# Earlier key stacking, per-sample order at the end of the experts, and interleaved ternary scaling in a two-layer attention and expert kernel

### Which function is being tuned?

```
x = x + conv_attention(ctx, ctx, norm(x))          # long convolution of k*v with a kernel per head
x = x + experts(norm(x))                           # 16 routed (top 2) and 2 shared, all of them run on every token
x = x + masked_attention(norm(x), ctx, mask)       # 16 heads of 8 channels
x = x + ternary_ffn(norm(x))

def masked_attention(target, source, mask):        # b c t
    q = Wq @ target + bq; k = Wk @ source + bk; v = Wv @ source + bv
    dot = einsum('bhdt,bhds->bhts', q, k) / sqrt(8)
    dot = mask2 * dot - (1 - mask2) * 1e6
    return einsum('bhts,bhds->bhdt', softmax(dot) * mask2, v)

def ternary_weight(w):                             # groups of 64
    scale = max(mean(abs(w_bf16)), 1e-8)
    return clip(round(w / scale), -1, 1) * scale

def ternary_ffn(x):                                # 256 -> 1024 -> 256
    h = square(relu(x @ ternary_weight(W_fc).T))
    return rms_norm(h) @ ternary_weight(W_proj).T
```

### Which lines change?

Keys: the bias and mask of the keys move to one instruction of VectorE, the splitting in three parts and the writing to DRAM move from the middle and the end of the experts to their start, and the stacking is issued by slot (12 DMAs of 8 rows, where there were 6), between expert weights. The mask rows go between expert weights too. End of the experts: VectorE finishes sample 0 (last weighted addition, statistics, normalization) ahead of sample 1, and splits the queries itself; ScalarE loads its function tables earlier. The ternary steps move to earlier experts, and GpSimd's four scalings of 1.9 us from behind the experts to behind the first four units of maxima. In the last part both normalizations of VectorE come behind `fold(1)`; the order of TensorE there (turn sample 0, turn the ternary weights, 16 rounds of `keep_warm`, turn sample 1) is as before.

```diff
--- before.py
+++ after.py
...
@@ -94,14 +93,14 @@
 FOLD_PIECES = 2
 
 TERNARY_EARLY = {
-    6: ("magnitude", 0, 0, 2), 7: ("magnitude", 0, 1, 2), 8: ("total", 0, 1, 4), 9: ("total", 0, 3, 4), 10: ("magnitude", 1, 1, 2),
-    11: ("total", 1, 1, 4), 12: ("total", 1, 3, 4), 13: ("above", 0, 1, 4), 14: ("above", 0, 3, 4), 15: ("above", 1, 1, 4), 16: ("above", 1, 3, 4),
+    5: ("total", 0, 0, 4), 6: ("magnitude", 0, 1, 2), 7: ("total", 0, 3, 4), 8: ("magnitude", 1, 0, 2), 9: ("total", 1, 1, 4),
+    10: ("magnitude", 1, 1, 2), 11: ("total", 1, 3, 4), 12: ("above", 0, 2, 4), 13: ("above", 1, 0, 4), 14: ("above", 1, 2, 4),
 }
 TERNARY_LATE = {
-    7: ("total", 0, 0, 4), 8: ("total", 0, 2, 4), 9: ("magnitude", 1, 0, 2), 10: ("total", 1, 0, 4), 11: ("total", 1, 2, 4),
-    12: ("above", 0, 0, 4), 13: ("above", 0, 2, 4), 14: ("above", 1, 0, 4), 15: ("above", 1, 2, 4),
+    4: ("magnitude", 0, 0, 2), 5: ("total", 0, 1, 4), 6: ("total", 0, 2, 4), 8: ("total", 1, 0, 4), 9: ("above", 0, 0, 4),
+    10: ("total", 1, 2, 4), 11: ("above", 0, 1, 4), 12: ("above", 0, 3, 4), 13: ("above", 1, 1, 4), 14: ("above", 1, 3, 4),
 }
-TERNARY_SHORT = {10: ("mean", 0, 0, 1), 11: ("limit", 0, 0, 1), 13: ("mean", 1, 0, 1), 14: ("limit", 1, 0, 1)}
+TERNARY_SHORT = {8: ("mean", 0, 0, 1), 9: ("limit", 0, 0, 1), 12: ("mean", 1, 0, 1), 13: ("limit", 1, 0, 1)}
 T_PIECES = 4
 T_STEPS = len(TERNARY_EARLY) + len(TERNARY_LATE) + len(TERNARY_SHORT) + 4
 OUT_BANK = (4, 5)
...
@@ -318,17 +318,16 @@
         for n in range(3):
             q.dma_start(dram[n].rearrange("c a l -> a c l"), parts[:, n, :]).then_inc(spilled, DMA)
 
-    def stack(q, dram, stacked):
-
-        for e in range(2):
-            for at, n in RUNS:
-                step = SLOTS_K[at + 1] - SLOTS_K[at] if n > 1 else 0
-                start = dram[SLOTS_K[at], 0, PAIRS * e]
-                src = bass.AP(start.tensor, start.offset, [[step * HD * H * BL, n], [H * BL, HD], [1, PAIRS * BL]])
-                q.dma_start(kz[SR * e + HD * at:SR * e + HD * (at + n), e], src).then_inc(stacked, DMA)
+    def stack(q, dram, e, stacked):
+
+        for slot in range(NSLOT):
+            start = dram[SLOTS_K[slot], 0, PAIRS * e]
+            src = bass.AP(start.tensor, start.offset, [[H * BL, HD], [1, PAIRS * BL]])
+            at = SR * e + HD * slot
+            q.dma_start(kz[at:at + HD, e], src).then_inc(stacked, DMA)
 
     SPILLED = 3 * DMA
-    STACKED = 2 * len(RUNS) * DMA
+    STACKED = 2 * NSLOT * DMA
 
 
     def norm_stats(s, b):
@@ -416,18 +415,28 @@
             for j in range(WS, WR):
                 weights_load(j)
             sp.wait_ge(convolved, CONV_PAIRS)
-            sp.dma_start(t_raw[:, 0, :].rearrange("p (n d) -> p n d", d=L), a["w_fc"]).then_inc(t_in, DMA)
-            sp.dma_start(t_raw[:, 1, :].rearrange("p (n h) -> p n h", h=HID), a["w_proj"]).then_inc(t_in, DMA)
+            sp.dma_start(t_raw[:, 0, :].rearrange("p (n d) -> p n d", d=L), a["w_fc"]).then_inc(t_in[0], DMA)
+            sp.dma_start(t_raw[:, 1, :].rearrange("p (n h) -> p n h", h=HID), a["w_proj"]).then_inc(t_in[1], DMA)
             sp.dma_start(pick_q[:, :, :, :].bitcast(U16), a["pick_q"]).then_inc(pick_in, DMA)
 
-            for j in range(WR, NE):
+            sp.wait_ge(k_parts, 1)
+            spill(sp, kpart, att_k_dram, k_spilled)
+            sp.wait_ge(k_spilled, SPILLED)
+            sp.wait_ge(kz_clear, 2)
+            stack(sp, att_k_dram, 0, k_stacked)
+            weights_load(WR)
+            stack(sp, att_k_dram, 1, k_stacked)
+            for j in range(WR + 1, WR + 3):
                 weights_load(j)
+
             sp.wait_ge(aug_step, AUG_STEPS)
             for t, slots in enumerate((SLOTS_Q, SLOTS_K)):
                 for s in range(NSLOT):
                     sp.dma_start(aug_dram[:, t, 1 + s], aug[:, t, 1 + slots[s], :]).then_inc(aug_out, DMA)
             sp.dma_start(aug_dram[:, 1, 0], aug[:, 1, 0, :]).then_inc(aug_out, DMA)
-            sp.wait_ge(kz_clear, 2)
+            for j in range(WR + 3, WR + 5):
+                weights_load(j)
+
             sp.wait_ge(aug_out, (2 * NSLOT + 1) * DMA)
             sp.wait_ge(cleared, 1)
             for b in range(B):
@@ -436,15 +445,13 @@
                         mask = aug_dram[b, t, 1]
                         src = bass.AP(mask.tensor, mask.offset, [[L, NSLOT], [0, PAIRS], [1, L]])
                         sp.dma_start(rows[MASK_AT[e]:MASK_AT[e] + NSLOT, :, L * b:L * b + L], src).then_inc(aug_in, DMA)
+                weights_load(WR + 5 + b)
             for e in range(2):
                 ones = aug_dram[0, 1, 0]
                 at = MAX_AT + PARTS * e
                 sp.dma_start(kz[at:at + PARTS, e, :, :], bass.AP(ones.tensor, ones.offset, [[0, PARTS], [0, B * PAIRS], [1, L]])).then_inc(aug_in, DMA)
-
-            sp.wait_ge(k_parts, 1)
-            spill(sp, kpart, att_k_dram, k_spilled)
-            sp.wait_ge(k_spilled, SPILLED)
-            stack(sp, att_k_dram, k_stacked)
+            for j in range(WR + 7, NE):
+                weights_load(j)
 
             for b in range(B):
                 sp.wait_ge(outed, b + 1)
@@ -493,6 +500,10 @@
             for j in range(1, WS):
                 weights_low(j)
 
+            pool.wait_ge(d_added, 1)
+            pool.wait_ge(k_high, 1)
+            nc.gpsimd.tensor_tensor(rest[:, 1, :], qkf[:, :], kpart[:, 0, :], ALU.subtract).then_inc(k_rest, 1)
+
             steps = [0]
 
             def then(ins):
@@ -511,10 +522,9 @@
                         then(nc.gpsimd.tensor_tensor(mwork[:, t, :], mwork[:, t, :], aug[:, t, 1 + n, :], ALU.subtract))
             assert steps[0] == AUG_STEPS
 
-            pool.wait_ge(mask_in, DMA)
-            pool.wait_ge(k_biased, 1)
-            nc.gpsimd.tensor_tensor(qkf[:, :], qkf[:, :], mask_all[:, :], ALU.mult).then_inc(kf_ok, 1)
-
+            pool.wait_ge(k_mid, 1)
+            pool.wait_ge(k_rest, 1)
+            nc.gpsimd.tensor_tensor(kpart[:, 2, :], rest[:, 1, :], kpart[:, 1, :], ALU.subtract).then_inc(k_parts, 1)
             for b in range(B):
                 pool.wait_ge(xn_ok, B + b + 1)
                 nc.gpsimd.tensor_tensor(x_all[:, b, :], x_all[:, b, :], xn[:, b, :], ALU.add).then_inc(xn_added, 1)
@@ -533,23 +543,14 @@
                 weights_low(j)
                 if j - 5 in HELPED:
                     add_scaled(HELPED.index(j - 5))
-                if j == 11:
-
-                    pool.wait_ge(k_high, 1)
-                    nc.gpsimd.tensor_tensor(rest[:, 1, :], qkf[:, :], kpart[:, 0, :], ALU.subtract).then_inc(k_rest, 1)
-                if j == 13:
-                    pool.wait_ge(k_mid, 1)
-                    pool.wait_ge(k_rest, 1)
-                    nc.gpsimd.tensor_tensor(kpart[:, 2, :], rest[:, 1, :], kpart[:, 1, :], ALU.subtract).then_inc(k_parts, 1)
             for n, j in enumerate(HELPED):
                 if j + 5 >= NE:
                     add_scaled(n)
 
-            pool.wait_ge(t_step, T_STEPS - 4)
-            for m in range(2):
-                for half in range(2):
-                    by_group, scale = t_piece(m, half, 2)[2], t_piece(m, half, 2)[4]
-                    nc.gpsimd.tensor_tensor(by_group, by_group, over_groups(scale), ALU.mult).then_inc(t_scaled, 1)
+            def scale_ternary(m, half):
+
+                by_group, scale = t_piece(m, half, 2)[2], t_piece(m, half, 2)[4]
+                nc.gpsimd.tensor_tensor(by_group, by_group, over_groups(scale), ALU.mult).then_inc(t_scaled, 1)
 
             for u in range(NQ):
                 m = mx[:, u]
@@ -563,6 +564,10 @@
                 nc.gpsimd.tensor_copy(parts[1], mrest[:, u]).then_inc(negated, 1)
                 pool.wait_ge(negated, 5 * u + 4)
                 nc.gpsimd.tensor_tensor(parts[2], mrest[:, u], parts[1], ALU.subtract).then_inc(negated, 1)
+                if u == 0:
+                    pool.wait_ge(t_step, T_STEPS - 4)
+                if u < 4:
+                    scale_ternary(*divmod(u, 2))
 
             for b in range(B):
                 pool.wait_ge(folded, FOLDED * b + 2 * (FOLD_PIECES if b else 1))
@@ -612,8 +617,8 @@
             for j in range(WS):
                 weights_high(j)
             clear(qs[MAX_AT:P].rearrange("p a l -> p (a l)").bitcast(F32), cleared)
-            act.wait_ge(kv_done, 1)
-            nc.scalar.activation(qkf[:, :], bank[:, KEY_BANK, :], ACT.Identity, bias=bqk[:, 1:2]).then_inc(k_biased, 1)
+            act.wait_ge(kf_ok, 1)
+            nc.scalar.copy(kpart[:, 0, :], qkf[:, :]).then_inc(k_high, 1)
 
             for b in range(B):
                 norm_root(act, 1, b)
@@ -628,6 +633,8 @@
                     "p r (q c) -> p r q c", c=32)[:, :, :, 0:HD]
                 nc.scalar.activation(dst, src, ACT.Identity, scale=mask_col[:, n % KB, n // KB:n // KB + 1]).then_inc(vo_ok, 1)
 
+            act.wait_ge(k_rest, 1)
+            nc.scalar.copy(kpart[:, 1, :], rest[:, 1, :]).then_inc(k_mid, 1)
             act.wait_ge(logged, 1)
```

(145 more changed lines are left out.)

1 line of the change is left out of this document (removed).

### Where does the old version spend its time?

One profiled execution on the slowest core, in us unless ns is written; L12 is line 12 of the kernel. 1 busy time (PEld: TensorE's weight loads), 2 busy tenths in 40 slices (PEclk: granted clock), 3 DMA queues, 4 the chain that ended last, 5 costly groups with the idle time before them and its releaser, 6 DMA issues.

```text
span 157.5 us, 3836 instructions; the slowest of 8 cores (154.1 to 157.5 us)
## 1 busy us (share of the span) xinstructions
PE 134.8 (86%) x1054; PEld 99.2 (63%) x1054; DVE 108.9 (69%) x234; ACT 96.7 (61%) x190; POOL 73.2 (46%) x120
## 2 busy tenths in 40 slices
PE   5999999787999999999771746997999997899771
PEld 4776775586988999999551334753344332778661
DVE  3826455638454699999996624799677986965962
ACT  5774972379565999653003240368978999856850
POOL 3055169779564799995069200234222410101740
PEclk9999999999999999999997585599999999999998
DMA  3999978920543655601413110000000000000001
GB/s 120 223 303 315 319 264 297 341 79 4 173 126 100 192 178 149 189 3 44 111 23 69 69 54 2 0 4 0 0 6 2 0 4 2 4 0 0 0 2 67
DMA packets 6377, 15.12 MB, mean 96 GB/s; under 512 B 742, under 2 KB 2037, under 8 KB 6005
## 3 DMA queue, kind: packets, MB, share of 16 engines
q1 hardware_dynamic: 6357, 14.88, 31.1%
HBM read 14.21 MB, written 0.67 MB: 94 GB/s over the span
## 4 chain that ended last, share of the span: by engine, by line
PE 58%; DMA 10%; SPq 8%; ACT 8%; issue 7%; DVE 6%; DVEq 1%; ACTq 0%
PE bank L1186 12%; DMA kz<-att_k_dram 7%; PE bank L1293 6%; PE bank L1224 6%; PE bank L1318 4%; PE bank L1097 4%; PE bank L1340 4%; PE bank L1278 3%; SPq L428 3%; PE bank L1076 2%; DMA att_k_dram<-kpart 2%; PE bank L1095 2%; PE bank L1077 2%; ACT work L714 2%; SPq L328 2%
## 5 line engine op out<-in xcount | busy, mean ns | idle before, releaser
L486 POOL TENSOR_TENSOR w_low<-w_raw,w_high 128x512 fp32r<-128x512 f32 x18 | 23.6, 1314 | 11.6 <-ACT w_high L585 11.6
L989 DVE TENSOR_REDUCE mx<-bank 128x2 f32<-128x512 f32 x32 | 21.1, 687 | 10.0 <-PE bank L1293 9.7
L1186 PE MATMUL bank<-x_high,w_high 128*128 128x256 f32 x72 | 23.1, 321 | 1.0 <-DVE y L864 1.0
L1186 PE MATMUL bank<-x_high,w_low 128*128 128x256 f32 x72 | 20.4, 284 | 0.0
L1186 PE MATMUL bank<-x_low,w_high 128*128 128x256 f32 x72 | 20.3, 283 | 0.0
L1224 PE MATMUL bank<-w_raw,y 128*128 128x256 f32 x72 | 18.5, 381 | 0.8 <-DVE y L864 0.5
L714 ACT ACTIVATE work<-bank 128x512 f32<-128x512 f32 x32 | 17.3, 601 | 2.1 <-PE bank L1318 1.5
L1076 PE MATMUL bank<-warm 128*128 128x256 bf16 x63 | 16.2, 297 | 1.6 <-DVE warm L765 1.6
L1293 PE MATMUL bank<-kz,qs 128*128 128x512 bf16 x32 | 13.4, 436 | 3.5 <-DMA kz<-att_k_dram 3.5
L1077 PE MATMUL bank<-warm 128*128 128x256 bf16 x63 | 16.2, 296 | 0.0
L1186 PEld LDWEIGHTS bank<-x_high,w_high 128*128 128x128 f32 x72 | 13.7, 191 | 1.9 <-issue 1.5
(11 more groups left out here) (193 smaller groups left out, 317.9 us busy)
## 6 DMA issues: line engine op xcount, KB each, us to landing
w_raw<-in_experts SPq DMA_DIRECT2D x18, 384.0 KB, 3.4
front<-in_toeplitz SPq DMA_DIRECT2D x8, 256.0 KB, 6.4
front<-in_w_fc SPq DMA_DIRECT2D x1, 1024.0 KB, 4.8
front<-in_w_proj SPq DMA_DIRECT2D x1, 1024.0 KB, 8.4
pick_q<-in_pick_q SPq DMA_DIRECT2D x1, 576.0 KB, 10.3
att_k_dram<-kpart SPq DMA_DIRECT2D x3, 128.0 KB, 2.7
kz<-att_k_dram SPq DMA_DIRECT2D x2, 192.0 KB
ctx_t<-in_ctx_t SPq DMA_DIRECT2D x1, 256.0 KB, 3.3
```

The source lines that it names most:

```text
L486: nc.gpsimd.tensor_tensor(w_low[:, s, :], w_raw[:, j % WR, 0:WU], w_high[:, s, :].bitcast(F32), ALU.subtract).then_inc(w_low_ok, 1)
L989: nc.vector.tensor_reduce(mx[:, u, i % KB, :, i // KB], bank[:, g % 3, :].rearrange("p (e s) -> p e s", e=2), AX_X, ALU.max).then_inc(redu ...
L1186: mm = nc.tensor.matmul(o, w[:, j % WS, c], xs[:, k, :], start=(k == 0 and n == 0), stop=(k == KB - 1 and n == 2))
```

### How long did it take before?

| what | span before, us | what is seen |
|---|---|---|
| engines, share of 157.5 us | | PE 86%, DVE 69%, ACT 61%, POOL 46% |
| experts | 32 to 78.6 | one expert takes 2.3 us of PE; in 60 to 78 us PE is busy 17.16 of 18 us, DVE 17.40 |
| end of experts to first `maxima` | 78.6 to 95.8 | PE has no matmul between 81.6 and 86.0 us, and again for most of 92.4 to 95.8 us |
| attention | 95.8 to 133.3 | DVE's maxima, then PE and ACT |
| last part | 133.3 to 157.5 | fold, turn, copy, then 8 hidden blocks |

### What was expected?

It took the queries, no longer the keys' DMA, to set the maxima's start. Sum: 158.95 - 10.6 - 1 + 6 + 7 = 160.4 us, perhaps 0.3 more for GpSimd's scaling; predicted 160.7 us, range 154.0 to 166.0.

### Did it help?

The kernel now needs 7.4% more time.

The change made the kernel slower: 171.31 us (169.91 to 171.85), beside 159.29 us of the kernel before in the same comparison; ratio 1.0737, 95% interval 1.0631 to 1.0843. The spans of the cores are 165.9 to 169.0 us, those of before 154.1 to 157.5 us.

A forecast was written before the change was run, and what follows sets the result against it.

The forecast's parts named there:

- The experts' stall: In the experts: SyncE issues weights 10 near 55 us instead of 50, landing near 58; 6 us of stall.
- The last part: Behind the attention: sample 0's normalization behind fold(1) delays the ternary weights' copies, and TensorE falls to half clock; 7 us lost.
- 5.4 us of lateness: In the last part: 3.9 us of ternary weight copies follow sample 0's later normalization and turn; 5.4 us lost.
- 1.6 us of half clock: In the last part: TensorE idles over 6 us, then runs 32 warming matmuls at half clock; some 1.6 us more.
- The end of the experts: Between experts and maxima: the queries set the start of the maxima, at about 85.2 us; 10.6 us gained.
- The clock at the maxima: At the start of the maxima: shorter gaps of TensorE save about 1 us of half clock.
- The added GpSimd scalings: Between the maxima: GpSimd's scaling, moved there, may add 0.3 us.
- The fall-back to the other side: In the experts: weights land within their slack, the stall is 1 us or less, and the time about 155.5 us.

### Why was the prediction too low?

It said 160.7 us in a range of 154.0 to 166.0 us; the change took 171.31 us, 5.3 us above the range. That it came out slower bears the forecast out little: slower had a chance of 0.43 and faster one of 0.40.

**Main cause of the outcome: the keys' early return from DRAM, put between the expert weights on SyncE.** The change issues the keys' writing and 12 transfers back (64 KB each) ahead of and between the weights of experts 7 and 8. With all weights first on SyncE, and only SyncE's order altered, the experts end 12.0 us earlier and the kernel takes 159.09 us instead of 171.31 us. With only the keys moved behind the weights it takes 160.89 us, with only the masks moved 170.48 us: it is the keys. With the keys' transfers cut to 1/8 of their bytes, same order and count, 7.6 of the 12.0 us went (median of the cores). The other 4.4 us remain with the weights' later issue (weights 7 at 44.76 us, where the kernel before had issued them at 39.67 us); how they divide between the keys' waits and issues and those of the masks is open.

**The experts' stall: expected 6 us, measured 12.0 us. This is the term that failed.** Of the miss of 10.6 us it makes 6.0 us; another 4.3 us come from the earlier start of the maxima, below. The prediction counted when SyncE would issue the weights and let them land in their usual 3 us. It expected weights 10 to be issued near 55 us, to land near 58 us, and so 6 us of stall; with the keys' bytes cut, weights 10 were issued at 54.49 us and split at 58.89 us on the slowest core (to split is ScalarE's making of the high part, the weights' first use), and the stall was 4.4 us by the median. With the change they were issued at 51.5 to 54.7 us, so the issue was not what it had wrong. But ScalarE's long waits, 7.48 and 5.85 us, were for weights 7 and 8, which it did not name. What it left out was the time of the transfers ahead: with the change, weights 8 were split 11.5 us behind their issue instead of 3.4 us. DMA share (of 16 engines) and GB/s, the last two columns of each stretch of 1 us, show how the keys travel; first alone, with SyncE's order and that of the last part both put back (nothing else is in flight there):

```profile
79.00:80.00 1.00, 1.00 (x11) 0.90 (x10) 0.84 (x3) 0.00 (x0) 0.00 (x0) 1.00 0.50 90
81.00:82.00 1.00, 0.32 (x2) 0.33 (x3) 0.79 (x4) 0.00 (x0) 0.00 (x0) 1.00 0.49 115
```

and with the change, among the weights:

```profile
46.00:47.00 1.00, 1.00 (x7) 0.69 (x5) 0.00 (x0) 0.00 (x0) 0.00 (x0) 1.00 1.01 176
47.00:48.00 1.00, 1.00 (x5) 0.66 (x4) 0.00 (x0) 0.00 (x0) 0.00 (x0) 1.00 1.03 130
...
55.00:56.00 1.00, 1.00 (x6) 1.00 (x6) 0.00 (x0) 0.00 (x0) 0.00 (x0) 0.50 0.77 73
56.00:57.00 1.00, 0.65 (x4) 0.36 (x2) 0.00 (x0) 0.00 (x0) 0.00 (x0) 0.50 1.08 108
```

Alone the keys hold a half of the 16 engines' time at 90 to 115 GB/s; by an estimate from these rates 768 KB then take 7 to 9 us. That the weights' shares on the engines which the keys hold land last is argued from this, not shown: no view here names the engines. It agrees with the Trainium skill, "DMA: Bandwidth & Descriptors": its section "Why a DMA increments its semaphore by 16 and not by 1" says that a transfer is divided over the largest number of engines, at most 16, that divides the slowest dimension of both sides, which for 8 rows is 8 and for 128 rows 16, and its section "Queues, rings and completion order" that each engine consumes its descriptors in ring order. The share of 0.50 agrees with the 8 of 16; the order on an engine no run here shows. The kernel before had sent the same keys as slices of three, two and one slot, and its share was 0.13 at 53 GB/s:

```profile
91.00:93.00 2.00, 1.36 (x10) 1.08 (x8) 0.54 (x2) 1.25 (x5) 0.00 (x0) 0.88 0.13 53
```

That is some two engines of 16, and by the Trainium skill, "DMA: Bandwidth & Descriptors", section "Why a DMA increments its semaphore by 16 and not by 1", a slowest dimension of 2 gives two. So the split by slots made the return quicker and took more engines for it. Whether the slices of before would have cost the weights less was not run.

A second way to the same lateness stays open. By estimates from these rows and one more, a busy engine moved some 25 GB/s for the slices of before, 21 GB/s for weights alone (179 GB/s at a share of 0.53, kernel before, 46 to 50 us), 11 to 15 GB/s for the slots alone, and 8 to 11 GB/s for slots and weights together in 46 to 48 us. So keys and weights may also have slowed each other on every engine, and not only have waited in turn; no run separates the two.

**The clock, inside that stall.** On the slowest core of the change, 4, TensorE stood 3.1 us for VectorE's `y` up to 53.75 us and 5.1 us for ScalarE's `scaled_out` up to 61.78 us; its granted clock was 0.50 (1.2 GHz) from 53 to 66 us. The prediction had no term for a half clock in the experts. In the chain of waits on that core the first expert behind the stall took 4.60 us at 0.50 (the first two rows), a later one 2.30 us at 1.00 (the last two):

```profile
61.78 2.04 PE bank L1233 x4
63.83 2.56 PE bank L1195 x12
...
68.74 0.87 PE bank L1233 x4
69.60 1.43 PE bank L1195 x12
```

So by an estimate from these rows some 2.3 us of that core's lateness are the clock's; no run separated it.

**The last part: expected 7 us, measured 6.95 us.** It was said that sample 0's normalization, put behind the fold of sample 1, holds up TensorE's turn and with it the ternary weights' turn and copies, and that an idle TensorE at half clock adds to it. With only that order put back the first hidden matmuls started 8.95 us behind the last gather's start instead of 15.9 us, and the kernel took 164.87 us. The change's own stretches show the clock: 1.00 up to 140 us, 0.50 from 142 to 148 us, 1.00 from 150 us.

```profile
138.00:140.00 2.00, 0.00 (x0) 0.00 (x0) 1.59 (x9) 1.88 (x3) 0.32 (x1) 1.00 0.00 0
...
142.00:144.00 2.00, 0.08 (x1) 0.12 (x2) 1.56 (x8) 0.00 (x0) 0.00 (x0) 0.50 0.00 0
146.00:148.00 2.00, 2.00 (x21) 1.93 (x20) 0.00 (x0) 2.00 (x3) 0.00 (x0) 0.50 0.05 8
```

The two parts of the sum, 5.4 us of lateness and 1.6 us of half clock, show in the timelines as well. The ternary weights' turn starts 7.0 us behind the last gather's end (137.35 us) with the change and 1.6 us behind it (133.28 us) before, and its 32 transposes take 3.62 us instead of 1.95 us. The first row is of the kernel before, the others are of the change:

```profile
134.85 1.95 PE L1328 MATMUL bank<-identb,front 128*128 128x128 bf16 x32
...
144.37 3.62 PE L1338 MATMUL bank<-identb,front 128*128 128x128 bf16 x32
...
147.33 1.95 ACT L728 CAST proj<-bank 128x1024 fp32r<-128x1024 bf16 x2
...
151.53 0.38 PE L1162 MATMUL bank<-ident,xn 128*128 128x128 f32 x2
```

One step of the path was another than said. The last copies end at 149.28 us, 3.5 us ahead of the first hidden matmuls (152.76 us); in between TensorE works off its 32 warming matmuls and turns sample 1. So TensorE's own order ended last, not the copies.

**The end of the experts: expected 10.6 us of earlier start, measured 6.15 to 6.3 us.** With the weights first the first maxima start at 88.25 us, with both orders back at 88.1 us, before the change at 94.4 us (medians). The mechanism holds: with both orders back the queries and not the keys release the maxima on all eight cores (with the weights first on seven; core 1 waited 1.9 us for the keys), and the normalization takes 0.41 instead of 1.54 us. The size was off by 4.3 us. 1.4 us of it: the 10.6 us were counted from core 3, whose maxima started at 95.8 us and so 1.4 us behind the median. 0.6 us: the experts' last matmul started at 78.8 us with both orders back, where it had started at 78.2 us on core 3. The other 2.3 us lie in the serial stretch from that matmul to the maxima, for which the prediction left 7.0 us (78.2 to 85.2) and which took 9.3 us (78.8 to 88.1). In it sample 0's placing waited for VectorE to read sample 1's queries out of bank 7, a dependency that the prediction did not see; the recorded wait there is 0.66 us. No run priced the parts of this stretch.

**The clock at the maxima: expected 1 us, measured 1.35 us** (37.05 to 35.7 us from the first maxima to the last gather). The granted clock is 1.00 there with the change (cores 0, 3, 4 and 7, 98 to 108 us), where it had been 0.50 on core 3 from 96 to 100 us. The added GpSimd scalings, for which 0.3 us was allowed, show no loss there.

The sum by stretches, from medians: 6.15 us earlier start, 11.9 us of lateness in the experts carried to it, 1.35 us back in the attention, 6.95 us lost in the last part and 0.25 us behind it: +11.6 us of span.

The fall-back to the other side, that the weights would land within their slack, did not happen: ScalarE waited 15.5 us in all for weights behind 28 us.

### What carries over to other kernels?

Work that is moved early because its data are ready still passes through the same queue: count for each transfer behind it both the later issue and the engine time of the bytes ahead of it, not its usual landing time. Transfers of 8 long rows held half of the DMA engines' time here (a share of 0.50 at 90 to 115 GB/s), and wide transfers issued behind them took 11.5 instead of 3.4 us; look at the DMA share beside the GB/s. And before an operation of one engine is put behind another, look in the order of the other engines for what stands behind its result: here 32 transposes, four copies and 32 warming matmuls stood behind one normalization of 0.41 us. With both orders put back, the remaining parts of this change gave 4.2%.

### What was not expected of the hardware?

Weights 8 took 11.5 us from issue to split at a DMA share near 1.0, with only 73 to 176 GB/s moved in most microseconds of 44 to 57 us; the median of the weight transfers in the kernel before had been 3.4 us. And with the keys cut to 1/8 of their bytes the cores' spans spread by 8.1 us (157.6 to 165.7 us), against 3.1 us with the full change, though all cores run the same program. SyncE issues more slowly on the odd cores: with the full change, twelve mask issues took 4.41 to 4.44 us on the four odd cores and 3.57 to 3.66 us on the four even ones. With the cut keys the three cores that ended their experts last (85.4, 87.7 and 89.3 us) were odd ones, and on them the granted clock had fallen to 0.50, while on the fourth odd core it stayed at 1.00 and the experts' last matmul started at 83.5 us. Why SyncE is slower on the odd cores stayed open.
